# Two slots for each convolution block and output stages that load their normalised input in three transfers

### What does this kernel compute?

```python
xn = layernorm(x)
u  = rmsnorm(xn) * norm1_w
uc = causal_depthwise_conv(u, dw_kernel, K=4) + dw_bias
uc = uc @ pw_w.T + pw_b                      # pointwise
xh = uc.reshape(b, l, 16, 64)
dt_x, Bx, Cx = split(einsum('blhd,kd->blhk', xh, x_proj_w))
dt = softplus(dt_x @ dt_proj_w.T + dt_proj_b)
# for each of 1024 channels x 48 states, over time:
h  = exp(dt * A) * h + (dt * xh) * Bx
y  = sum_s(h * Cx)
x1 = xn + y @ out_proj_w.T + out_proj_b
h2 = rmsnorm(x1) * norm2_w
s  = x1 + (silu(h2 @ gate_w.T) * (h2 @ up_w.T)) @ down_w.T
g  = silu(int8_linear(xn, ffn_weight) + ffn_bias)
out = x + s * g
```

### Which lines change?

The convolution blocks of a front take slots 51, 53, ... 65 and each is evicted one slot after it; everything behind them in a front moves by six slots, and a front is 106 slots long where it was 100. For the two fronts of the head the map from steps to times keeps the order of TensorE, with the loads 3 units later. An output stage issues its whole normalised input in three transfers (2, 3 and 3 column blocks) right behind its y input, eight slots before its first product, in place of eight transfers in two buffers. The early part of the tail has four buffers for the same input where it had two. Output stores come one slot earlier.

```diff
-    def xn_cols(u, o):
+    def xn_cols(u, o, n=1):
         return AP(g_xn.tensor, u * TS * D + o * 128,
-                  [[D, 128], [128 * D, 4], [1, 128]])
+                  [[D, 128], [128 * D, 4], [1, 128 * n]])
-    def add_xn(t, q, c0):
+    def add_xn(t, q, c0, step=128):
...
-                     lhsT=FA(c0 + i * 128, 128), rhs=idf.ap(),
+                     lhsT=FA(c0 + i * step, 128), rhs=idf.ap(),
...
+    XNO = ((A2, 0, 2), (C2, 2, 3), (C2 + 1536, 5, 3))
+    TXN = (A2, A2 + 512, G2, G2 + 512)
...
-    LEN = {"F": 100, "O": 116, "P": 44, "T": 106}
+    LEN = {"F": 106, "O": 116, "P": 44, "T": 106}
...  (RT: the head's map)
-        if due < 61:
-            t = 40 + 3.7 * (due - 51)
+        if due < 67:
+            t = 40 + 1.85 * (due - 51)
...  (q_rest, t_rest, a_rest, v_rest: steps behind the convolution + 6)
-            yield 56 + o
+            yield 62 + o
...  (q_out)
+        for i, (c0, o, n) in enumerate(XNO):
+            q.dma_start(out=FA(c0, 512 * n).rearrange(
+                            "p (a b) -> p a b", a=4), in_=xn_cols(u, o, n)
+                        ).then_inc(s["xno%d" % i], 16)
         for o in range(8):
             yield o - 4
             if o >= 4:
                 q_load(q, w0 + o, g_op[o], 0, 1024)
-            if o >= 2:
-                done(q, Q0[ph] + o - 2)
-            q.dma_start(out=FA(A2 + (o % 2) * 512).rearrange(
-                            "p (a b) -> p a b", a=4), in_=xn_cols(u, o)
-                        ).then_inc(s["xn_ld%d" % (o % 2)], 16)
...
-            if o >= 6:
-                q_out_store(q, u, b, t0, o - 6)
-        for o in range(2, 8):
-            yield DN + 7 * o // 2 + 13
+            if o >= 5:
+                q_out_store(q, u, b, t0, o - 5)
+        for o in range(3, 8):
+            yield DN + 7 * o // 2 + 12
             q_out_store(q, u, b, t0, o)
...  (q_early)
+        q.wait_ge(s["o_st0"], 64 * 6)
+        q.wait_ge(s["o_st1"], 64 * 6)
         for i in range(16):
             o, v = i // 2, i % 2
-            if i >= 2:
-                yield TP + 2 * i - 2
-                q.wait_ge(s["mm"], q0 + 16 + i - 1)
-            q.dma_start(out=FA(A2 + v * 512).rearrange(
+            if i >= 4:
+                yield TP + 2 * i - 6
+                q.wait_ge(s["mm"], q0 + 16 + i - 3)
+            q.dma_start(out=FA(TXN[i % 4]).rearrange(
...  (sync_program, the head)
-                 (RT(0, d) for d in q_rest(q, 0)),
-                 (RT(1, d) for d in q_rest(q, 1)))
+                 (RT(0, d) + 3 for d in q_rest(q, 0)),
+                 (RT(1, d) + 3 for d in q_rest(q, 1)))
...  (t_rest)
         for o in range(8):
-            yield 51 + o
+            yield 51 + 2 * o
             q = q0 + 16 + o
...  (t_out)
-            n = 8 * u + o
-            t.wait_ge(s["xn_ld%d" % (o % 2)], 16 * (n // 2 + 1))
-            add_xn(t, q, A2 + (o % 2) * 512)
+            i = 0 if o < 2 else 1 if o < 5 else 2
+            c0, o0, n = XNO[i]
+            t.wait_ge(s["xno%d" % i], 16 * (u + 1))
+            add_xn(t, q, c0 + (o - o0) * 128, 128 * n)
...  (a_rest)
         for o in range(8):
             q = q0 + 16 + o
-            yield 51 + o
             if 0 < o < 7:
+                yield 51 + 2 * o
                 taps(o + 1)
+            yield 52 + 2 * o
             a.wait_ge(s["mm"], q + 1)
             a.activation(out=BA(UC + o * 512), in_=bank(q), func=AF.Identity,
                          bias=col(C_DWB + o)).then_inc(s["ev%d" % (q % 2)], 1)
```

More of the change, by code:

```diff
@@ L313, in RT @@
     def RT(u, due):
-        if due < 61:
-            t = 40 + 3.7 * (due - 51)
-        elif due < 72:
-            t = 71 + 1.8 * (due - 62)
+        if due < 67:
+            t = 40 + 1.85 * (due - 51)
+        elif due < 78:
+            t = 71 + 1.8 * (due - 68)
         else:
-            t = 87 + 2.0 * (due - 73)
+            t = 87 + 2.0 * (due - 79)
         return t + 88 * u
@@ L479, in q_rest @@
             kind, i = mixed(k)
-            yield 69 + k
+            yield 75 + k
             if u == 0 and k == 0:
@@ L487, in q_rest @@
                 q_dt_store(q, u, c, o0, (k - 7) // 2)
-        yield 92
+        yield 98
         q_dt_store(q, u, c, o0, 7)
@@ L611, in q_early @@
                         ).then_inc(s["ty_ld%d" % v], 16)
+        q.wait_ge(s["o_st0"], 64 * 6)
+        q.wait_ge(s["o_st1"], 64 * 6)
         for i in range(16):
             o, v = i // 2, i % 2
-            if i >= 2:
-                yield TP + 2 * i - 2
-                q.wait_ge(s["mm"], q0 + 16 + i - 1)
-            q.dma_start(out=FA(A2 + v * 512).rearrange(
+            if i >= 4:
+                yield TP + 2 * i - 6
+                q.wait_ge(s["mm"], q0 + 16 + i - 3)
+            q.dma_start(out=FA(TXN[i % 4]).rearrange(
                             "p (a b) -> p a b", a=4), in_=xn_cols(6 + v, o)
-                        ).then_inc(s["xn_ld%d" % v], 16)
+                        ).then_inc(s["xn_ld%d" % (i % 4)], 16)
             if v and 1 <= o <= 4:
@@ L846, in t_rest @@
         for o in range(8):
-            yield 62 + o
+            yield 68 + o
             q, w = q0 + 24 + o, w0 + o
@@ L859, in t_rest @@
         for kk in range(20):
-            yield 73 + kk
+            yield 79 + kk
             q, w = q0 + 32 + kk, w0 + 8 + kk
@@ L969, in t_early @@
             t_free(t, q)
-            t.wait_ge(s["xn_ld%d" % v], 16 * ((48 + i) // 2 + 1))
-            add_xn(t, q, A2 + v * 512)
+            t.wait_ge(s["xn_ld%d" % (i % 4)], 16 * (i // 4 + 1))
+            add_xn(t, q, TXN[i % 4])
             for k in range(7):
@@ L1287, in a_rest @@
                          bias=col(C_DWB + o)).then_inc(s["ev%d" % (q % 2)], 1)
-        yield 61
+        yield 67
         a.wait_ge(s["mm"], q0 + 24)
@@ L1316, in a_rest @@
             q = q0 + 32 + k
-            yield 73 + k
+            yield 79 + k
             a.wait_ge(s["mm"], q + 1)
@@ L1339, in a_rest @@
                          ).then_inc(s["sp"], 1)
-            yield 74 + k
+            yield 80 + k
             a.activation(out=sr, in_=bank(q), func=AF.Relu,
@@ L1632, in v_rest @@
             n = 8 * u + j
-            yield 77 + 2 * j, True
+            yield 83 + 2 * j, True
             v.wait_ge(s["sp"], 3 * n + 3)
```

### Where does the old version spend its time?

The page is one execution under the profiler, slowest core; times in us unless marked ns, Lnnn a source line. Parts: engine busy times, 40 slices in busy tenths (PEclk is TensorE's granted clock), DMA queues, the critical chain, the costliest instruction groups (busy, mean ns, idle before and its releaser), DMA issues.

```text
span 5345.8 us, 52008 instructions; the slowest of 8 cores (5330.0 to 5345.8 us)
## 1 busy us (share of the span) xinstructions
PE 3135.7 (59%) x10800; PEld 1174.7 (22%) x10800; DVE 4864.4 (91%) x2946; ACT 2799.3 (52%) x4248; POOL 3311.8 (62%) x1600
## 2 busy tenths in 40 slices
PE   4923655633554756557547466575665656655479
PEld 2300211200211222222113122221222222211234
DVE  4199899999999999999999999999999999999954
ACT  4636667645766644444477665444444444444431
POOL 2057667677767666666676766666666666667720
PEclk9955676855675978778759587786877877877679
DMA  8533555522342543444325244444344344433314
GB/s 150 149 100 94 99 134 89 148 53 66 78 123 68 134 105 97 117 110 105 103 68 130 77 99 122 110 109 113 104 110 112 99 121 103 105 114 96 94 59 144
DMA packets 268581, 562.77 MB, mean 105 GB/s; under 512 B 26864, under 2 KB 92272, under 8 KB 267440
## 3 DMA queue, kind: packets, MB, share of 16 engines
q1 hardware_dynamic: 266608, 539.50, 38.8%
q0 software_dynamic: 1664, 19.93, 2.7%
HBM read 495.62 MB, written 103.56 MB: 112 GB/s over the span
## 4 chain that ended last, share of the span: by engine, by line
DVE 47%; issue 22%; PE 13%; ACT 11%; DMA 5%; DVEq 1%; POOL 1%; SPq 1%; ACTq 0%; POOLq 0%
DVE hb L1816 37%; DVE wb L1798 6%; ACT pa L1477 5%; PE pg L841 4%; DMA fa<-g_xn 2%; DMA fa<-xT 1%; PE pg L867 1%; ACT cy L1482 1%; PE pa L1011 1%; PE py L1018 1%; PE pg L887 1%; DVE ba L1674 1%; PE pg L854 1%; PE pg L186 1%; PE pg L916 1%
## 5 line engine op out<-in xcount | busy, mean ns | idle before, releaser
L1890 POOL TENSOR_TENSOR mb<-hb,bcl 128x1024 bf16<-128x1024 f32 x1536 | 3268.9, 2129 | 1804.5 <-DVE wb L1798 1498.0
L1477 ACT ACTIVATE pa<-dtr,cols 128x1024 f32<-128x1024 f32 x1536 | 1716.5, 1118 | 1945.0 <-DVE hb L1816 1938.4
L1061 PE MATMUL py<-mb,sel 128*128 128x512 bf16 x3072 | 1165.3, 485 | 1509.2 <-POOL mb L1890 1418.9
L1816 DVE TENSOR_TENSOR_SCAN hb<-pa,cy,wb 128x1024 f32<-128x1024 f32 x768 | 1760.8, 2330 | 48.4 <-ACT pa L1477 44.1
L1816 DVE TENSOR_TENSOR_SCAN hb<-pa,wb 128x1024 f32<-128x1024 f32 x768 | 1709.8, 2268 | 62.9 <-ACT cy L1482 61.1
L1798 DVE TENSOR_TENSOR wb<-dur,bcl 128x3072 bf16<-128x3072 bf16 x512 | 938.9, 1834 | 13.5 <-DMA dur<-g_du 13.2
L1061 PEld LDWEIGHTS py<-mb,sel 128*128 128x128 bf16 x3072 | 262.3, 103 | 2334.0 <-issue 2194.9
L916 PE MATMUL pg<-ba,wst 128*128 128x512 bf16 x1536 | 439.2, 442 | 258.9 <-DVE fa L1667 180.0
L867 PE MATMUL pg<-ba,wst 128*128 128x512 bf16 x1280 | 331.5, 409 | 107.2 <-ACT fa L1341 98.1
L916 PEld LDWEIGHTS pg<-ba,wst 128*128 128x128 bf16 x1536 | 159.5, 109 | 532.0 <-issue 423.4
L929 PE MATMUL pg<-ba,wst 128*128 128x512 bf16 x768 | 219.8, 451 | 46.5 <-ACT fa L1386 46.4
(11 more groups left out here) (179 smaller groups left out, 2596.7 us busy)
## 6 DMA issues: line engine op xcount, KB each, us to landing
dtr<-g_dt SPq DMA_DIRECT2D x256, 512.0 KB
dur<-g_du SPq DMA_DIRECT2D x256, 256.0 KB
wst<-g_gu SPq DMA_DIRECT2D x112, 512.0 KB, 4.0
wst<-g_dn SPq DMA_DIRECT2D x56, 512.0 KB, 8.3
wst<-g_bcw SPq DMA_DIRECT2D x96, 256.0 KB, 3.7
fa<-x SPq DMA_DIRECT2D x32, 512.0 KB, 4.9
g_xn<-fa SPq DMA_DIRECT2D x32, 512.0 KB, 4.4
wst<-g_pw SPq DMA_DIRECT2D x64, 256.0 KB, 4.9
```

The costliest lines, as they stand in the source:

```text
L1061: i = t.matmul(out=sl(py, hf * 512, 512), lhsT=sl(sel, d8 * 128, 128), rhs=sl(mb, (J % 4) * TN + hf * 512, 512), start=first, stop=last, s ...
L1477: a.activation(out=sl(pa, (J % 2) * TN, TN), in_=sl(dtr, (dd % 3) * TN, TN), func=AF.Exp, scale=col(C_A + ti)).then_inc(s["exp"], 1)
L1816: v.tensor_tensor_scan(out=sl(hb, (J % 3) * TN, TN), data0=sl(pa, (J % 2) * TN, TN), data1=sl(wb, (g % 2) * 3072 + (j % 3) * TN, TN), init ...
L1890: g.tensor_tensor(out=sl(mb, (J % 4) * TN, TN), in0=sl(hb, (J % 3) * TN, TN), in1=sl(bcl, ((c % 2) * 12 + 6 + ti) * TN, TN), op=ALU.mult). ...
```

### What were the times without the change?

| what | us |
| --- | --- |
| measured, median of 3 | 5388.42 |
| the profiled execution: its time / the span of its slowest core | 5347.29 / 5345.8 |
| VectorE (DVE) busy | 4864.4 (91%) |
| scans L1816, 768 with and 768 without a carried start | 2.330 and 2.268 each |
| products wb L1798, 512 | 1.834 each |
| DVE busy in the 4830 us from 270 to 5100 us | 4676.5 |
| TensorE (PE), ScalarE (ACT), GpSimd (POOL) busy | 3135.7, 2799.3, 3311.8 |
| granted TensorE clock, share of full, mean of the core | 0.754 |

### What was expected?

Between head and tail VectorE was taken to set the pace, so only its idle time could be won: 45 plus 40 us removed, less about 15 us coming back, 70 us, giving 5320 us, range 5280 to 5375 us.

### Faster or slower?

Faster: a run takes 2.6% less time than it did.

The changed kernel takes 5259.20 us (median of 4 runs, 5228.20 to 5272.61) against 5388.11 us for the kernel before on the same chip (5386.73 to 5409.18): a ratio of 0.9742, 95% interval 0.9696 to 0.9788, 128.9 us less. The forecast was 5320 us with a range from 5280 to 5375 us; the gain is 1.8 times the 70 us forecast.

What follows compares the result with a forecast made beforehand.

Steps and rivals of the forecast that it cites:

- The convolution slots: Background fronts: TensorE needs 3.87 us against slots of 2.9 us; two slots to a block remove nearly all of 45 us.
- The output stages: First products wait for their block of normalised input; three larger transfers issued eight slots ahead remove 40 us.
- the 15 us that were to come back: Deducted from the 45 plus 40 us: fuller overlap with GpSimd and blocks at the lower clock, about 15 us.
- The other side: Gaps keep TensorE's clock low, 34 us more; delayed replicated inputs, 79 us more; 5460 us; chance of slower 0.05.
- the burst at the start of an output stage: In the other side: it delays the replicated inputs by 13 us in each of six stages, 79 us more.

### Why the gain was nearly twice the forecast

The main cause of the 129 us (5388.11 to 5259.20 us) is that VectorE, which sets the pace of 1536 scans, no longer waits in three places. Each part was put into the kernel before by itself and read by the cores at a granted clock of at least 0.745 (before: 5348.2 us): two slots for each convolution block take 61 us off, the transfers issued ahead of an output stage 56 us, the earlier output stores 12 us. In the two traces the idle time of VectorE falls from 57.7 to 13.3 us in the convolution slots, from 44.3 to 1.0 us at the first products, and from 13.2 to 0 us at slots 84 to 96 of the output stages.

The three parts sum to 129 us, and that this is the difference of the medians too is chance: read by such cores, the whole change takes 117 us off (5222.4 us against 5339.1 us in the profiled execution before). By the ratios the parts sum to 3.3% where the whole is 2.6%, which their intervals allow. So they add up nearly, with a small overlap: with two slots to a block alone, the idle time at the first products was 7.6 us lower as well. Two smaller parts of the change were not run by themselves: the later loads of the head went only with the two slots, the four buffers of the tail only with the whole change. The traces bound both: from the start to the first scan the kernel takes 4.6 us more, from the last scan to the end 2.3 us less, and in the early part of the tail VectorE waits 3.9 us where it waited 4.2, though TensorE waits 13.0 us for its input there where it waited 29.2.

**The convolution slots: right in mechanism, about right in size.** The forecast was that TensorE cannot supply a block and two y matmuls, 3.44 plus 0.43 us, in a slot of 2.9 us, that this costs 45 us in 48 slots, and that a second slot removes it. The traces show 44.4 us less idle time there (57.7 less 13.3). That it is supply, and not the order on ScalarE, two runs show: with the eviction one slot later but one block to a slot the time stayed the same (ratio 0.9995), with TensorE still at 3.87 us a slot without a gap; with two slots but the eviction back in the slot of its block the kernel took 5238.34 us (ratio 0.9760), as good as the whole change (0.9742). Two slots alone were worth 61 us, more than the 45: the convolution slots of that kernel lost 53.2 us of idle time and its first products 7.6. The sum had counted only the 0.9 us a slot. It left out a wait of 5.1 us behind the first pointwise weights of the first background front, and a gap of 2.65 us in each of two fronts, where TensorE waited for ScalarE's diagonal weights; VectorE lost 10.9 and 12.0 us in those two fronts, 7.0 to 7.8 us in the others without that wait.

**The output stages: right in mechanism, near in size, and the size partly by luck.** The forecast was that VectorE loses some 40 us because a first product waits for its block of the normalised input, loaded only when an earlier product has been evicted. In the traces it is 43.3 us (44.3 less 1.0), and the transfers alone were worth 56 us. But the 40 us were read from the row of waits for the exponential, 44.1 us, and only 28.4 of these lie at the first products; 11.4 lie in the convolution slots. Another 15.9 us at the first products are waits for the carry, which the forecast did not count there. The two errors nearly cancel. With eight transfers of 256 KB in place of three larger ones, all issued at the same early place, the kernel took 5217.01 us (ratio 0.9708): it is the lead, not the size.

**What was left out: the earlier stores.** The forecast gave them no term. They were worth 12 us alone (ratio 0.9954, interval 0.9928 to 0.9981). In three of six output stages the first load of the residual input had been issued in the very slot of the replicated inputs (dtr for the exponentials, dur for the products wb), behind them and two weight loads, and VectorE waited 4 to 5 us for it; issued 10.7 us ahead of them it is there in time. The row for it (13.3 us, 3 times) stood in the trace, and the diff moved just these issues.

**The step that failed most: the 15 us that were to come back.** The forecast took 15 us off for fuller overlap with GpSimd and for blocks at the lower clock. No row gave a price for either, and neither came. Of the 48 convolution blocks, 8 took over 5 us, at the lower clock for most of their time, before, and 7 after. VectorE's busy time fell by 10.1 us, 4864.4 to 4854.3, and did not grow: the term had the wrong sign, 25 us of error by itself. The fall lies in the products wb, 938.9 to 928.1 us, and goes with the output stages: with the transfers ahead alone VectorE was busy 4855.7 us, with two slots to a block alone 4865.3 us. Before, ten products wb in the slots of the first products took 2.71 to 3.39 us where the usual is 1.78 us; after, none there takes over 2.4 us. One of the ten (timeline of the kernel before, first output stage):

```profile
1920.12 2.13 POOL L1890 TENSOR_TENSOR mb<-hb,bcl 128x1024 bf16<-128x1024 f32 x1 [8.00 <-PE py L1061]
1921.58 2.35 DVE L1816 TENSOR_TENSOR_SCAN hb<-pa,cy,wb 128x1024 f32<-128x1024 f32 x1 [4.14 <-ACT pa L1477]
1922.69 0.69 ACT L1355 ACTIVATE fa<-pg,cols 128x512 f32<-128x512 f32 x1 [1.35 <-PE pg L887]
1923.17 2.12 POOL L1890 TENSOR_TENSOR mb<-hb,bcl 128x1024 bf16<-128x1024 f32 x1 [0.92 <-PE py L1061]
1923.28 1.11 ACT L1477 ACTIVATE pa<-dtr,cols 128x1024 f32<-128x1024 f32 x1
1923.85 3.06 DVE L1798 TENSOR_TENSOR wb<-dur,bcl 128x3072 bf16<-128x3072 bf16 x1
```

GpSimd, idle for 8.00 and then 0.92 us until y matmuls were done, starts a multiplication at 1923.17 and is still in it when VectorE's product begins at 1923.85; it ends 1.44 us later, and VectorE's product is 1.28 us longer than usual. In the same stage after, the products take 1.78 and 1.79 us. So a stall of TensorE cost twice there: once as a wait, and once as a product lengthened beside a late GpSimd. The Trainium skill, "SBUF — State Buffer", SBUF: two separate sides, says that a VectorE operation with two SBUF inputs and a GpSimd operation that reads SBUF shut each other out for a whole instruction. The durations above fit with that; no run here took GpSimd away to prove it.

**The other side: not there.** A TensorE with gaps, its clock low and its blocks at 6.65 us, was the strongest way to a slower kernel. In the convolution slots of the third and fifth background front the granted clock is 0.93 and 0.94 after (0.94 and 0.93 before), near 2.4 GHz, with TensorE busy 46 of 59 and of 58 us, and all blocks but the first of each take 3.60 to 3.67 us. The Trainium skill, "TensorE: Matmul & The Clock Gate", What's actually happening, has the throttled state as the default, released by activity. The trace agrees: the first block of a front, behind lighter work, took 5.12 to 6.54 us and the second 3.60. Nor did the burst at the start of an output stage hold the replicated inputs up: VectorE's waits for them grew from 13.2 to 23.2 us in the whole kernel, but the 10.0 us lie in the first two fronts, far from any output stage.

In sum, from the traces: 44.4 in the convolution slots, 43.3 at the first products, 13.2 for the residual input, 8.4 of idle time in other places, and 10.1 of busy time, 119.4 us; the forecast had 45, 40, 0, 0 and minus 15. The 10 us between the traces and the medians lie within the scatter of the runs.

### What carries over to other kernels?

Where one engine sets the pace and the others serve it in a fixed order of slots, compare the work of each engine per slot with the slot: here a stage that needs 3.87 us in slots of 2.9 us stalled the pace with either order of the evictions, and spreading it cost nothing measurable, since the added slots were full anyway. Read every row of the waits of the pacing engine against every hunk of the diff, the small ones too: here a row of 13 us answered to a hunk of four lines. And don't charge for more overlap unless a row shows its price; here a stall also lengthened work behind it.

### What did the runs show that was not expected?

- A product wb of VectorE takes 1.78 us as a rule. Begun while a multiplication of GpSimd is under way, it ends 1.6 us after that multiplication, however much of it is left: 1.60 to 1.67 us in all of the 60 cases before and 60 after in which the timelines show the two singly. With 1.44, 1.46 and 1.78 us left, the products took 3.06, 3.07 and 3.39 us. One of 3.37 us, with 1.76 us left, stands in the kernel with two slots a block and the eviction in the slot of its block, where VectorE itself had not waited: it is the late GpSimd that the long products go with.
- The first convolution block of every front ran largely at the lower clock (5.12 to 6.65 us where 3.60 is usual; in the fourth front before, the pair of y matmuls ahead of it had taken 1.01 us where 0.59 is usual, so the clock was low already). In the kernel after, gaps of 0.60 to 1.86 us between later blocks left all but one of them at 3.60 to 3.67 us; the one, at 5.44 us, came behind waits of 3.08, 1.60 and 1.45 us with only y matmuls between.
- A transfer of 256 KB of the normalised input took 4.0 us from issue to landing in the kernel before, as the median; issued ahead in one batch, those of 512 KB take 8.8 and those of 768 KB 11.4 us, and hardly anything is lost by it (1.0 us of VectorE's time at the first products), since they start eight slots ahead.
